# Reordering the first three heads of a four-layer graph network, and moving its small loads

## The diff under test

The edge attributes go to a contiguous buffer (rows of 32, each partition's 16 rows in one piece), after the eleventh chunk instead of the eighth; the row of ones is written by GpSimd into the transposed buffer instead. The loads of q1 and k1 move to the weights of layer 1's second product. On TensorE the edge counts come between the two chunks of head 0's product, and head 2's product comes ahead of head 1's transpose and aggregation; six filler matmuls move behind head 0's product. Head 2's weights are split as those of heads 3 to 7 are. ScalarE's and VectorE's lists follow that order, and in layer 0's last step the second attention's transpose is copied one hidden block earlier.

```diff
-FIRST = 3
+FIRST = 2
@@
-        ea = lay[:, 0, 0:ET * (EA + 1)].rearrange("p (t c) -> p t c", t=ET)
+        ea = lay[:, 0, 0:ET * EA].rearrange("p (t c) -> p t c", t=ET)
@@ SyncE
+                if n == L1D["msg_W2", 0]:
+                    sp.dma_start(qk[:, :, 0:H3], tiles(io["L3_gnn_q1"])).then_inc(ev("ld_qk"), 16)
+                    sp.dma_start(qk[:, :, H3:2 * H3], tiles(io["L3_gnn_k1"])).then_inc(ev("ld_qk"), 16)
...
-                if n == 7:
-                    sp.wait_ge(ev("edge_zeros"), 2)
-                    sp.dma_start(ea[:, :, 0:EA], io["edge_attr_32"].rearrange("(p t) c -> p t c", t=ET)).then_inc(ev("ld_edge"), 16)
+                if n == 10:
+                    sp.dma_start(lay[:, 0, 0:ET * EA], io["edge_attr_32"].rearrange("(p t) c -> p (t c)", t=ET)).then_inc(ev("ld_edge"), 16)
+                    sp.wait_ge(ev("edge_zeros"), 1)
                     sp.dma_start(eW1[0:EA, :], io["L1_gnn_edge_W1"]).then_inc(ev("ld_edge"), 16)
...
-                    sp.dma_start(qk[:, :, 0:H3], tiles(io["L3_gnn_q1"])).then_inc(ev("ld_qk"), 16)
-                    sp.dma_start(qk[:, :, H3:2 * H3], tiles(io["L3_gnn_k1"])).then_inc(ev("ld_qk"), 16)
@@ TensorE
             transposes(0, X)
+            w1(0, 0, L0W1[0, 0], 0)
+            count_edges()
+            w1(0, 1, L0W1[0, 1], 0)
+            pe.wait_ge(ev("ld_bst"), 16 * 4)
+            pe.transpose(SB[:, 1, 0:NB], bst, ident[0:NB, 0:NB]).then_inc(ev("bst"), 1)
             keep_busy(6, SB[:, 0, :])
-
-            for g in range(H0):
+            spread(0)
+            w1(1, 0, L0W1[1, 0], 0)
+            turn(0)
+            w1(1, 1, L0W1[1, 1], 0)
+            aggregate_T(0)
+            w1(2, 0, L0W1[2, 0], 0)
+            spread(1)
+            w1(2, 1, L0W1[2, 1], 0)
+            turn(1)
+            w2(0, 0, L0W2[0, 0], True, False)
+            aggregate_T(1)
+            spread(2)
+            w2(0, 1, L0W2[0, 1], False, False)
+            for g in range(3, H0):
...
@@ ScalarE
+            act.activation(xhi, xT[:, :], ACT.Copy).then_inc(ev("x_hi"), 1)
+            h_out(0, L0W1[0, 1])
+            act.wait_ge(ev("bst"), 1)
+            act.activation(biasT[:, :], SB[:, 1, 0:NB], ACT.Copy).then_inc(ev("biasT"), 1)
+            expo(0)
+            turned_out(0)
+            hi_chunk(L0W1[2, 0])
+            h_out(1, L0W1[1, 1])
+            hi_chunk(L0W1[2, 1])
+            elu_exp(0)
+            expo(1)
+            h_out(2, L0W1[2, 1])
+            turned_out(1)
+            hi_chunk(L0W1[3, 0])
+            elu_exp(1)
+            expo(2)
+            hi_chunk(L0W1[3, 1])
...
@@ VectorE
+            dve.wait_ge(ev("x_hi"), 1)
+            dve.tensor_tensor(xlo, xT[:, :], xhi.bitcast(F32), ALU.subtract).then_inc(ev("x_lo"), 1)
+            edge_counts()
+            dots(0)
+            scores(0)
+            weights(0)
+            lo_chunk(L0W1[2, 0])
+            dots(1)
+            lo_chunk(L0W1[2, 1])
+            elu_in(0)
+            scores(1)
+            elu_end(0)
+            weights(1)
+            dots(2)
+            lo_chunk(L0W1[3, 0])
+            elu_in(1)
+            scores(2)
+            lo(L0W1[3, 1], 0)
+            elu_end(1)
+            weights(2)
+            lo(L0W1[3, 1], 1)
...
-                    dve.memset(ea[:, :, EA], 1.0).then_inc(ev("ea_ones"), 1)
@@ GpSimd
+            pool.memset(lay[EA:EA + 1, 1:3, :], 1.0).then_inc(ev("ea_ones"), 1)
+            pool.wait_ge(used, L0W2[5, 1] + 1)
+            pool.memset(elT[EA:EA + 1, 2, 0:512], 1.0).then_inc(ev("ea_ones"), 1)
```

More of the change, by code:

```diff
@@ L581, in edge_transposes @@
                     pe.wait_ge(ev("ld_edge"), 16 * 5)
-                    pe.wait_ge(ev("ea_ones"), 1)
                     pe.wait_ge(ev("z"), H0)
@@ L587, in edge_transposes @@
                 for j in range(4):
-                    last = pe.transpose(TP[0:EA + 1, q % 2, j * P:(j + 1) * P], ea[:, 4 * q + j, :], ident[:, :])
+                    last = pe.transpose(TP[0:EA, q % 2, j * P:(j + 1) * P], ea[:, 4 * q + j, :], ident[:, :])
                 last.then_inc(ev("ea_T"), 1)
@@ L594, in edge_hidden @@
                     pe.wait_ge(ev("ea_out"), ET // 4 - 1 + n)
+                    pe.wait_ge(ev("ea_ones"), 2)
                 elif n < 6:
@@ L606, in _ @@
             transposes(0, X)
-            keep_busy(6, SB[:, 0, :])
-            for g in range(H0):
+            w1(0, 0, L0W1[0, 0], 0)
[3 more added lines that the diff above has]
+            pe.transpose(SB[:, 1, 0:NB], bst, ident[0:NB, 0:NB]).then_inc(ev("bst"), 1)
+            keep_busy(6, SB[:, 0, :])
+            spread(0)
[12 more added lines that the diff above has]
+            for g in range(3, H0):
                 w1(g, 0, L0W1[g, 0], 0)
-                if g >= 1:
-                    turn(g - 1)
+                turn(g - 1)
                 w1(g, 1, L0W1[g, 1], 0)
[L614 to L621, removed]
+                aggregate_T(g - 1)
+                w2(g - LAG, 0, L0W2[g - LAG, 0], False, False)
                 spread(g)
-                if g >= LAG:
-                    w2(g - LAG, 1, L0W2[g - LAG, 1], False, False)
+                w2(g - LAG, 1, L0W2[g - LAG, 1], False, False)
             turn(H0 - 1)
@@ L1006, in ea_out @@
                 act.wait_ge(ev("ea_T"), q + 1)
-                act.activation(ea_T(q)[0:EA + 1, :], TP[0:EA + 1, q % 2, :], ACT.Copy).then_inc(ev("ea_out"), 1)
+                act.activation(ea_T(q)[0:EA, :], TP[0:EA, q % 2, :], ACT.Copy).then_inc(ev("ea_out"), 1)
             def hid_out(n):
@@ L1025, in _, with hi_chunk @@
                 act.dma_start(idx[:, j, :], io[name].rearrange("(p t) -> p t", t=ET)).then_inc(ev("ld_idx"), 16)
+            def hi_chunk(n):
+                for h in range(2):
+                    hi(n, h)
             xt_half(0, 0)
[L1027 to L1032, removed]
-                h_out(g, L0W1[g, 1])
[L1034 to L1044, removed]
+            act.wait_ge(ev("xt1"), 1)
+            act.wait_ge(ev("xt0"), 1)
+            act.activation(xhi, xT[:, :], ACT.Copy).then_inc(ev("x_hi"), 1)
[15 more added lines that the diff above has]
+            hi_chunk(L0W1[3, 1])
+            for g in range(3, H0):
+                turned_out(g - 1)
+                if g < H0 - 1:
+                    hi_chunk(L0W1[g + 1, 0])
+                h_out(g, L0W1[g, 1])
+                if g < H0 - 1:
+                    hi_chunk(L0W1[g + 1, 1])
+                elu_exp(g - 1)
                 expo(g)
@@ L1052, in _ @@
                 if q == 0:
-                    act.wait_ge(ev("edge_zeros"), 2)
+                    act.wait_ge(ev("ea_zeros"), 1)
                 ea_out(q)
             final_out(G0F, L0W2[H0 - 1, 1])
-            for n in range(3):
+            for n in range(2):
                 hid_out(n)
             expo(G0F)
+            hid_out(2)
+            turned_out(G0F)
             hid_out(3)
-            turned_out(G0F)
             for n in range(4, 6):
@@ L1401, in _, with lo_chunk @@
                 dve.tensor_scalar(ohk[:, t, :], iota16[:, :], idf[:, 1, t:t + 1], None, ALU.is_equal).then_inc(ev("onehots"), 1)
[L1402 to L1408, removed]
-                dots(g)
[L1410 to L1416, removed]
+            def lo_chunk(n):
+                for h in range(2):
+                    lo(n, h)
+            dve.wait_ge(ev("x_hi"), 1)
[19 more added lines that the diff above has]
+            lo(L0W1[3, 1], 1)
+            for g in range(3, H0):
+                if g < H0 - 1:
+                    lo_chunk(L0W1[g + 1, 0])
+                dots(g)
+                if g < H0 - 1:
+                    lo_chunk(L0W1[g + 1, 1])
+                elu_in(g - 1)
                 scores(g)
-                if g >= 1:
-                    elu_end(g - 1)
+                elu_end(g - 1)
                 weights(g)
@@ L1634, in _ @@
                                pattern=[[-1, P]], channel_multiplier=1).then_inc(ev("consts"), 1)
-            pool.memset(lay[:, 1:3, :], 0.0).then_inc(ev("edge_zeros"), 1)
             pool.memset(eW1, 0.0).then_inc(ev("edge_zeros"), 1)
+            pool.memset(lay[:, 1:3, :], 0.0).then_inc(ev("ea_zeros"), 1)
+            pool.wait_ge(ev("ea_zeros"), 1)
+            pool.memset(lay[EA:EA + 1, 1:3, :], 1.0).then_inc(ev("ea_ones"), 1)
+            pool.wait_ge(used, L0W2[5, 1] + 1)
+            pool.memset(elT[EA:EA + 1, 2, 0:512], 1.0).then_inc(ev("ea_ones"), 1)
             for k in range(5):
```

## The program it belongs to

```python
# layer 0, for each of 8 heads: W1 is 768 x 768 per head
h = (x @ W1).reshape(n, heads, out_ch)
alpha_src = jnp.einsum('nhc,hc->nh', h, a_src)
alpha_dst = jnp.einsum('nhc,hc->nh', h, a_dst)
e = leaky_relu(alpha_src[src] + alpha_dst[dst], 0.2)
p = jnp.exp(e - segment_max(e, dst)[dst])
alpha = p / segment_sum(p, dst)[dst]
out = segment_sum(h[src] * alpha[:, :, None], dst) + b      # then elu, then a second such layer with W2
# layer 1: a weight for each of 2048 edges from its 32 attributes
ew = sigmoid(relu(edge_attr @ edge_W1 + edge_b1) @ edge_W2 + edge_b2)
# layer 3 uses q1, k1: 768 x 4 each
```

## Where the time went without the edit

| what | value |
|---|---|
| median of three executions | 461.7 us |
| profiled execution: its time, its span | 464.32 us, 462.5 us |
| TensorE (PE) busy | 430.4 us, 93% |
| VectorE (DVE) busy | 231.4 us, 50% |
| ScalarE (ACT) busy | 134.2 us, 29% |
| read from HBM | 109.74 MB, 238 GB/s over the span |
| 35 to 40 us: DMA share, rate | 0.32, 64 GB/s |
| 40 to 45 us: DMA share, rate | 0.94, 227 GB/s |
| 45 to 50 us: PE busy | 1.01 us of 5 |
| 50 to 60 us: PE busy, granted clock | 7.55 us of 10, 0.66 |
| 80 to 100 us: PE, DVE, ACT busy | 20.00, 16.10, 10.54 us of 20 |
| 100 to 160 us: PE busy | 60.00 us of 60 |

### Profiler output for the unedited kernel

One profiled execution on the slowest core, in us unless ns is written; L12 is line 12 of the kernel. 1 busy time (PEld: TensorE's weight loads), 2 busy tenths in 40 slices (PEclk: granted clock), 3 DMA queues, 4 the chain that ended last, 5 costly groups with the idle time before them and its releaser, 6 DMA issues.

```text
span 462.5 us, 6065 instructions
## 1 busy us (share of the span) xinstructions
PE 430.4 (93%) x2382; PEld 346.7 (75%) x2382; DVE 231.4 (50%) x521; ACT 134.2 (29%) x195; POOL 5.6 (1%) x17
## 2 busy tenths in 40 slices
PE   5988499999999999999999999998989989969994
PEld 4555288778766689999579979975456669968983
DVE  5542765976653367520044430024684656278743
ACT  1120453345121320000148840100123227446410
POOL 2000000000000000000000000000000000000000
PEclk9999799999999999999999979999999999999998
DMA  8996999999988706999982003483997938400000
GB/s 292 383 386 175 389 401 402 402 400 401 372 305 264 248 1 235 365 401 398 311 291 91 0 2 131 144 288 122 294 330 302 395 122 303 174 1 1 0 1 34
DMA packets 43539, 110.52 MB, mean 239 GB/s; under 512 B 6404, under 2 KB 7025, under 8 KB 43256
## 3 DMA queue, kind: packets, MB, share of 16 engines
q1 hardware_dynamic: 43080, 110.12, 65.4%
q10 hardware_dynamic: 432, 0.02, 0.1%
HBM read 109.74 MB, written 0.39 MB: 238 GB/s over the span
## 4 chain that ended last, share of the span: by engine, by line
PE 61%; issue 19%; SPq 8%; DVE 7%; ACT 2%; DMA 2%; POOL 0%; POOLq 0%; DVEq 0%
PE AC L438 17%; PE AC L670 10%; PE HP L438 3%; SPq L397 2%; PE AC L728 2%; PE HP L453 2%; PE HP L452 2%; PE HP L451 2%; PE SB L774 2%; PE TP L534 2%; DMA raw<-L_gnn_W_dram 2%; PE HP L758 2%; PE TP L758 2%; SPq L317 2%; PE AC L788 2%
## 5 line engine op out<-in xcount | busy, mean ns | idle before, releaser
L438 PE MATMUL AC<-raw,elT 128*128 128x384 f32 x256 | 87.8, 496 | 0.0
L438 PEld LDWEIGHTS AC<-raw,elT 128*128 128x128 f32 x256 | 48.3, 195 | 30.4 <-issue 2.4
L1238 DVE TENSOR_TENSOR parts<-raw,parts 128x1152 fp32r<-128x1152 f32 x40 | 52.5, 1355 | 33.0 <-ACT parts L956 32.6
L956 ACT ACTIVATE parts<-raw 128x1152 fp32r<-128x1152 f32 x40 | 44.8, 1158 | 17.1 <-DMA raw<-L_gnn_W_dram 11.5
L670 PE MATMUL AC<-lay,raw 128*128 128x128 f32 x432 | 48.9, 275 | 0.0
L670 PEld LDWEIGHTS AC<-lay,raw 128*128 128x128 f32 x432 | 48.5, 192 | 0.2 <-issue 0.2
L438 PE MATMUL HP<-raw,xT 128*128 128x384 f32 (+1 forms) x120 | 45.7, 530 | 0.1
L451 PE MATMUL HP<-parts 128*128 128x384 f32 x96 | 34.5, 359 | 1.2 <-DVE parts L1243 0.6
L438 PEld LDWEIGHTS HP<-raw,xT 128*128 128x128 f32 x120 | 22.1, 191 | 17.2 <-issue 8.6
L453 PE MATMUL HP<-parts 128*128 128x384 f32 x96 | 32.1, 335 | 0.0
L452 PE MATMUL HP<-parts 128*128 128x384 f32 x96 | 32.1, 335 | 0.0
(11 more groups left out here) (217 smaller groups left out, 581.4 us busy)
## 6 DMA issues: line engine op xcount, KB each, us to landing
raw<-L_gnn_W_dram SPq DMA_DIRECT2D x42, 1152.0 KB, 11.9
raw<-L_gnn_W_type_dram SPq DMA_DIRECT2D x12, 1152.0 KB, 6.5
raw<-L_gnn_W_dram SPq DMA_DIRECT2D x16, 768.0 KB, 5.7
raw<-L_gnn_msg_W_dram SPq DMA_DIRECT2D x6, 1152.0 KB, 13.2
raw<-L_gnn_agg_W_dram SPq DMA_DIRECT2D x4, 1152.0 KB, 6.9
G<-L_gnn_a_src_dram SPq DMA_DIRECT2D x10, 384.0 KB, 11.5
G<-L_gnn_a_dst_dram SPq DMA_DIRECT2D x10, 384.0 KB, 13.1
raw<-L_gnn_W_dram SPq DMA_DIRECT2D x6, 384.0 KB, 5.8
```

The lines of the kernel that those rows point to most:

```text
L438: last = pe.matmul(o, left(kt), w[:, j, a:b], start=start and j == 0, stop=stop and j == k - 1)
L956: act.activation(hi_of(k), half_of(k), ACT.Copy).then_inc(ev("hi_made"), 1)
L1238: dve.tensor_tensor(lo_of(k), half_of(k), hi_of(k).bitcast(F32), ALU.subtract).then_inc(ev("lo_made"), 1)
```

## Measured

Faster: a run takes 1.5% less time than it did.

The changed kernel takes 454.74 us (452.80 to 455.48, four executions) against 462.3 us for the kernel before beside it: a ratio of 0.985, 95% interval 0.981 to 0.990. It is faster by 7.6 us, where 453.7 us had been forecast for a kernel of 461.7 us.

A forecast was written before the change was run, and what follows sets the result against it. TensorE was taken to bound layer 0 once it runs, small loads holding the chain ahead of head 3; -8.6 - 1.4 + 3 - 2.2 + 2 = -7.2 us, plus a half to one microsecond more, gave 453.7 us, range 449.5 to 458.

The forecast's parts named there:

- The late chunk: Ahead of head 3: TensorE's 6.44 us idle before head 2's spread and the slow product behind it, 6.4 + 2.2 = 8.6 us, nearly all removed.
- The ninth chunk at about 37 us: Head 3's first weight chunk, asked for at 39.24 us before, should come at about 37 us with contiguous, later small loads.
- Split of head 2, a saving of 1.4 us: Head 2's product on TensorE: a split chunk takes 3.15 us against about 3.9, saving 1.4 us for two chunks.
- 2 us of cost in another term: Head 1's transpose waits about 2 us for VectorE, which must first split head 2; counted as +2 us.
- Head 1's product 3 us later: Counts cannot start before the last one-hot at 13.6 us, so head 0's second chunk waits; head 1's product starts about 3 us later.
- The two short waits of the old order, 2.2 us: TensorE's two short waits before the old transposes, 2.2 us together, go away.
- A half to one microsecond in layer 0's last step: The earlier copy in layer 0's last step gains a half to one microsecond beyond the -7.2 us sum.
- The sum of the order: Terms besides the late chunk: split -1.4, head 1's product +3, short waits -2.2, head 1's transpose +2 us.
- the 8.0 us of the forecast: Whole kernel: 453.7 us forecast for a kernel of 461.7 us; faster by over 1% given 0.78.
- The way to 463 us: Strongest opposing case: 5 us more VectorE and ScalarE work ahead of head 3 delays transposes, clock drops; 463 us, no separate chance.
- The gain stays to the end: Later stages are TensorE's, so the gain should stay; moved q1 and k1 loads fall where SyncE mostly waits for buffers.

## Review

### Why the prediction was right, and which step missed

The main cause of the 7.6 us is the small loads: their layout, and then their place in SyncE's list. In the kernel before, the edge attributes came as 2048 rows of 128 bytes after the eighth chunk; the issue of the next load stood for 11.49 us, the ninth chunk of weights was asked for at 39.24 us and was used from 47.70 us, and TensorE idled 6.44 us and then ran a product in 6.20 us instead of 4.04 us. With the new loads and the old order of layer 0's heads, the chunk was there at 39.13 us, the idle time and the slow product were gone, and the kernel took 452.61 us, a ratio of 0.983 (0.978 to 0.988), as much as the whole change (454.74 us, 0.985). With the old loads put back alone the kernel took 459.36 us, 0.998 (0.995 to 1.001): no gain clear of the noise was left. Both kernels keep the earlier copy in layer 0's last step, worth about 1.2 us by the trace, so the copy and the new order together give no more than that interval allows.

Point by point:

- **The late chunk, forecast at 8.6 us.** Right. The new loads with the old order moved the start of layer 1's edge gather forward by 10.8 us (238.46 to 227.69 us), 1.2 us of it from layer 0's last step, so about 9.6 us. Between the medians it is less, 7.85 us with the copy (452.61 against 460.46 us); the trace before is of an execution of 464.32 us, so its share may be too large, and one trace of each doesn't settle it. The layout of the edge attributes is the largest part, 6.4 us by the trace: with it alone the issue of 11.49 us became 0.90 us, and the kernel took 455.3 us (0.990). Moving q1 and k1 as well ended a dip of the DMA to 166 GB/s, for 0.4 to 0.9 us, and the later place of the edge loads gave 2.2 to 2.7 us more, depending on whether the arrival of x is taken off. The forecast did not part these three. The Trainium skill (DMA: Bandwidth & Descriptors, Specifications) wants at least 512 bytes per transfer for the full rate; the trace agrees: the DMA rate at 35 to 40 us was 64 GB/s with the 2048 packets of 128 bytes, 166 GB/s without them, and 381 GB/s with the 16-byte pieces of q1 and k1 moved too.
- **The ninth chunk at about 37 us.** A little early: it was there at 39.13 us where only the loads were new. ScalarE still waited 2.46 us for it, TensorE no longer for anything made from it, so the miss cost nothing.
- **Split of head 2, a saving of 1.4 us.** This step missed as a gain. The product did get as short as forecast (a chunk in about 3.2 us, 32.05 to 35.26 us), but VectorE's 5.3 us of low parts stand ahead of head 1's weights, and TensorE waits 2.38 us there. With head 2 not split that wait is gone, and the kernel takes 453.33 us, no slower. The forecast had the wait too, as 2 us of cost in another term: the two terms together came out about right.
- **Head 1's product 3 us later, because the counts wait for the last one-hot.** Right in size: 22.94 us against 19.77 us, after a wait of 2.19 us for the last one-hot. That cause is only about half of it: with the counts put back behind head 0's product the start came to 21.53 us, 1.4 us earlier, as VectorE's new list has its arithmetic on the counts ahead of head 0's dots, and TensorE waited 1.84 us for those. It brought no time: 454.55 us.
- **The two short waits of the old order, 2.2 us.** Right: the waits of 0.89 and 1.31 us before the transposes of heads 0 and 1 have no counterpart after, save for the 2.38 us just named and 0.34 us before head 2's.
- **A half to one microsecond in layer 0's last step.** Slightly low: the wait of 1.19 us before the second attention's transpose is gone.
- **The sum of the order, a cost of 1.4 us (-1.4 + 3 - 2.2 + 2).** The sign was right: with the new loads, layer 1's gather starts 1.7 us later with the new order than with the old one (229.39 and 227.69 us). The times of the two, 0.985 and 0.983, have intervals that overlap, so this cost stands on one trace of each. In the traces the terms add up to -9.6 + 1.7 - 1.2 = -9.1 us; that the 7.6 us between the medians lie so near the 8.0 us of the forecast is in part luck.
- **The way to 463 us, transposes held up by the extra work and a lower clock.** Only the first half came: head 1's transpose waits 2.38 us, but in the changed kernel's trace the clock stayed at its upper level behind it, and the products ran in 4.04 us.
- **The gain stays to the end.** Right: between 60 us and the gather TensorE is kept waiting by no load in either trace. The later loads of q1 and k1 take SyncE 7.4 us at 193 to 200 us, and TensorE is busy for the whole of 190 to 200 us.

### What to carry to other kernels

A small load is not priced by its bytes: 256 KB in 128-byte rows, in the middle of a stream of large chunks, held the issue of everything behind it by 11 us here, so lay out such a tensor in one run per partition and put it after the chunks that are needed next. Read who waits for the late chunk before reordering the engines' lists: here the reordering hid part of a wait that the loads remove whole. A faster product that needs another engine's work first is worth only what that engine has to spare at that place.

### What was not expected of the hardware

The same idle time did not always cost clock. Ahead of head 1's transpose TensorE idled 2.38, 2.36 and 2.37 us in three kernels with the new order; in the changed kernel the product behind it ran in 4.04 us at the upper level of the clock (2.4 GHz, granted share 1.00 at 40 to 45 us), in the one with the old loads and the one with the counts put back in 5.53 and 5.55 us, with shares of 0.66 and 0.69, so partly at the lower level (1.2 GHz). Why it held in one and fell in two is open. The same goes for a product of layer 1 that no kernel here changed, behind the short idle times at the end of the gather: 8.28 us in four of the eight profiled executions, and 9.01, 9.35, 10.00 and 10.07 us in the others. A single trace of such a kernel can thus differ from another by about 2 us through the clock alone, and the difference of 11.6 us between the two spans above is the larger for it.
